# Dense products of the 64-wide passes: the second tile of a pair on partitions 64 to 127, products of the two tiles in turn

### What is the reference?

```python
# layer 0, three times:   agg = segment_sum(edge_weight[:, None] * (h @ W[i])[src], dst)
# layer 1, three times:   agg = segment_sum(norm[:, None] * (h @ W.T + b)[src], dst)   # 64 -> 128 -> 128 -> 64
# layer 2, once:          agg = segment_sum(feat_src[src], dst)
# layer 3, once:          attention over the edges, with an MLP of the edge attributes
```

### What does the change do?

In 64-wide passes the second tile of a pair is written to partitions 64 to 127 of its PSUM bank, where it was written to partitions 0 to 63. The two blocks of a job are multiplied together, when the second one is due: first half of the one, first half of the other, second half of the one, second half of the other. 128-wide passes and the rest of 71 columns are as before.

```diff
-        dense = [psum[:, 2 + x, :] for x in range(2)]
+        def dense(x, w):
+            first = x * D if w == D else 0
+            return psum[first:first + w, 2 + x, :]
...
-                    dve.tensor_tensor(to, dense[x][0:w, 0:cols], to, ALU.add).then_inc(dense_added, 1)
+                    dve.tensor_tensor(to, dense(x, w)[:, 0:cols], to, ALU.add).then_inc(dense_added, 1)
...
-                for j in range(2):
-                    last = pe.matmul(dense[x][0:w, 0:cols], t_ring(job % SLOTS, w)[:, j, :],
-                                     a_ring[:, e % SLOTS, j, 0:cols], start=job == 0 and j == 0,
+                def half(n, j):
+                    x, job = (n % 2, n // 2) if both else (0, n)
+                    return pe.matmul(dense(x, w)[:, 0:cols], t_ring(job % SLOTS, w)[:, j, :],
+                                     a_ring[:, n % SLOTS, j, 0:cols], start=job == 0 and j == 0,
                                      stop=job == JOBS - 1 and j == 1)
-                last.then_inc(dense_used, 1)
+
+                if w == D and both:
+                    if x == 1:
+                        for j in range(2):
+                            for n in (e - 1, e):
+                                last = half(n, j)
+                                if j == 1:
+                                    last.then_inc(dense_used, 1)
+                else:
+                    half(e, 0)
+                    half(e, 1).then_inc(dense_used, 1)
```

### What did one profiled run look like?

How to read it: one execution, slowest core, us unless ns; L and a number is a source line. 1 busy time by engine, 2 the same in 40 slices (tenths; PEclk the granted TensorE clock), 3 DMA queues, 4 the chain that set the end, 5 groups by cost and what they waited for, 6 DMA issues and landing times.

```text
span 16026.8 us, 281228 instructions
## 1 busy us (share of the span) xinstructions
PE 12511.8 (78%) x54826; PEld 6935.1 (43%) x54826; DVE 10490.6 (65%) x32727; ACT 3016.4 (19%) x4249; POOL 11438.3 (71%) x11204
## 2 busy tenths in 40 slices
PE   5654544468887888788888888886666668999998
PEld 3332333233343334444544453333222226777776
DVE  6655555556565556777676756676555556888888
ACT  0000000010001000333233323332222221222222
POOL 5777777767775777477767767775777774777775
PEclk9999999999987998899899979996555557999998
DMA  7811111146654665577677756664111114566664
GB/s 295 356 17 15 15 15 15 15 115 191 192 166 142 189 187 157 181 237 233 204 224 229 234 174 198 198 200 108 33 33 33 33 33 114 153 153 152 152 153 121
DMA packets 1508304, 2269.60 MB, mean 142 GB/s; under 512 B 728651, under 2 KB 932811, under 8 KB 1488940
## 3 DMA queue, kind: packets, MB, share of 16 engines
q1 hardware_dynamic: 1065744, 1740.76, 33.9%
q0 software_dynamic: 417280, 476.00, 15.0%
q10 hardware_dynamic: 24348, 42.84, 0.8%
HBM read 1926.62 MB, written 331.85 MB: 141 GB/s over the span
## 4 chain that ended last, share of the span: by engine, by line
PE 53%; DVE 14%; DMA 11%; issue 11%; POOL 6%; DVEq 4%; ACT 1%; POOLq 0%; SPq 0%; ACTq 0%
PE psum L1658 16%; PE psum L1642 11%; DMA a_d<-wide 9%; DVE wide L1236 7%; POOL ring L652 6%; PE psum L1818 4%; PE psum L1714 3%; PE psum L1717 3%; PE psum L1844 3%; PE psum L1833 3%; DVEq L1163 2%; PE psum L1721 2%; DVE agg L1160 2%; PE psum L1602 2%; DVE ring L1146 2%
## 5 line engine op out<-in xcount | busy, mean ns | idle before, releaser
L652 POOL DMA_INDIRECT ring<-table,idx x10592 | 10505.9, 992 | 3900.5 <-issue 2888.8
L1642 PE MATMUL psum<-ring 128*64 128x128 f32 (+1 forms) x17856 | 4240.5, 345 | 2621.1 <-issue 1017.6
L1160 DVE TENSOR_TENSOR agg<-psum,agg 64x128 f32 (+1 forms) x10592 | 3001.0, 283 | 3818.1 <-PE psum L1642 3439.3
L1642 PEld LDWEIGHTS psum<-ring 128*64 128x64 f32 (+1 forms) x17856 | 2493.5, 180 | 5085.2 <-issue 3508.1
L1658 PE MATMUL psum<-xn_flat,stage 128*64 128x512 f32 (+3 forms) x8820 | 4070.0, 588 | 8.6 <-DMA xn_flat<-a_d 5.4
L1146 DVE TENSOR_SCALAR ring<-iota,dst_l,weight 128x128 f32<-128x128 f32 x7264 | 2534.9, 350 | 748.6 <-issue 498.9
L1658 PEld LDWEIGHTS psum<-xn_flat,stage 128*64 128x64 f32 (+1 forms) x8820 | 1321.1, 172 | 1353.1 <-issue 1308.2
L1236 DVE RECIPROCAL wide<-wide 128x512 f32<-128x512 f32 x416 | 1389.8, 3341 | 0.7
L726 ACT COPY idx<-src_i 128x16 int32 (+1 forms) x558 | 112.9, 202 | 6662.2 <-PE psum L1642 6608.1
L1721 PE MATMUL psum<-hist_hi,stage 128*128 128x98 bf16 x3344 | 793.6, 243 | 407.2 <-DVE hist_hi L1285 393.8
L677 POOL DMA_INDIRECT a_d<-wide x544 | 880.5, 1619 | 171.7 <-issue 166.6
(11 more groups left out here) (249 smaller groups left out, 11778.8 us busy)
## 6 DMA issues: line engine op xcount, KB each, us to landing
xn_flat<-a_d SPq DMA_DIRECT2D x1960, 512.0 KB
a_d<-wide SPq DMA_DIRECT2D x9, 25088.0 KB, 176.1
ring<-table,idx POOLq DMA_INDIRECT x10592
wide<-in_dst_rows SPq DMA_DIRECT2D x208, 512.0 KB
stage<-table SPq DMA_DIRECT2D x490, 128.0 KB
wide<-w_table SPq DMA_DIRECT2D x1664, 32.0 KB
wide<-edge_d SPq DMA_DIRECT2D x208, 256.0 KB
wide<-mask_d SPq DMA_DIRECT2D x416, 128.0 KB
```

The source lines that it names most:

```text
L652: pool.indirect_dma_start(gathered[:, k, 0:PASS_WIDTH[q]], None, table, bass.IndirectOffsetOnAxis(ap=idx[:, x, k:k + 1], axis=0))\
L1160: dve.tensor_tensor(to, (window3[k % 2] if q == 7 else window[k % 4])[0:w], to, ALU.add).then_inc(added, 1)
L1642: pe.matmul(window[k % 4][0:w], gathered[:, k, 0:w], onehot[:, k % ONEHOTS, :], start=True, stop=True)\
```

### How fast was the old version?

| | |
|---|---|
| median of three | 16028.51 us (16019.68 to 16035.86) |
| profiled execution | 16028.67 us, its span 16026.8 us |
| busy share of the span | PE 78%, PEld 43%, DVE 65%, ACT 19%, POOL 71% |
| dense products 64 wide, 512 columns | 4704 records, 2354.4 us busy |
| dense products 128 wide, 512 columns | 3136 records, 1532.7 us busy |
| chunk sums of 64 wide passes | 13376 records, 3410.5 us busy |
| gathers by GpSimd | 10592, 10505.9 us busy |

### What did the forecast say?

In three 64-wide passes TensorE (at most 1.22 us per chunk) and gathers (one per 1.29 us) were taken to run neck and neck. Gains of about 95 us (waits) or 170 us (pace) led to 115 us: 15,915 us, range 15,840 to 16,050.

### Faster or slower?

The edit hardly moved the run time (-0.37%).

The kernel after the change takes 15962.95 us (median of 6 runs, 15961.89 to 15973.69) against 16025.51 us for the kernel before on the same chips (6 runs). The ratio is 0.9963, 95% interval 0.9953 to 0.9973: about 63 us faster.

A forecast was written before the change was run, and what follows sets the result against it.

The forecast's parts named there:

- The products overlap, eight in the time of five: 64-wide dense passes: a pair of blocks' eight products take about five places, 2.3 us for 3.7, on separate column halves.
- Little reaches the end, since the gathers have their own pace: 64-wide passes: TensorE falls to about 0.95 us per chunk, but GpSimd's gathers limit the gain, taken as 115 us.
- the forecast of 32 us per pass: 64-wide passes: 254 waits for TensorE shrink from 0.41 to 0.31 us, saving 32 us per pass of 1120 gathers.
- The upper bound of the gain, 170 us for three passes: 64-wide passes: gathers reach one per 1.24 us, saving 0.05 us on each of 1120 gathers in three passes.
- Three passes gain: All three 64-wide dense passes save alike, about 95 us in three from shorter waits.
- The price of a wait: GpSimd's gathers waiting for TensorE: 0.41 us each, expected to shrink to the 0.31 us of the others.
- The strongest way to slower: 64-wide passes: no overlap, or a falling clock, and 3.7 us bursts delay VectorE and gathers, 16,110 us; slower chance 0.19.
- The 128-wide passes stay: The 128-wide passes keep their time, with no gain or loss.

### Why was the prediction right in direction and where it missed?

The main cause: with the second tile on the other half of the array's columns, two dense blocks take the time of one (eight records in 1.87 us, where four took 1.86 us). In the 64-wide passes 1 and 2 that takes TensorE out of the gathers' way, and these passes end at GpSimd's own pace, 1412 and 1413 us for 1443 and 1453 us, 71 us together. In pass 5 it gained nothing (1466 to 1472 us), since the dense bursts that stand in the way there are those between the steps of a layer of the edge MLP, which follow one another in a loop; with the same bursts moved to where VectorE is at its reciprocal, pass 5 ended in 1401 us. (A block is four records, one tile's share of a job; a burst is what is multiplied back to back; a pass is measured from its first to its last gather.) Forecast were 15,915 us, measured 15,963 us; the whole gain forecast was 115 us.

- **The products overlap, eight in the time of five.** Right, and better than said: in the time of four. With the products of the two tiles in turn but both tiles on one half of the columns a pair took 3.6 us and the kernel 16,319 us; with the second tile on the other half but no alternation passes 1 and 2 gained only 17 and 27 us. So it takes both, and the half is what makes it a gain. The Trainium skill, TensorE: Matmul & The Clock Gate, Part 3, gives 2.38 times for three column tiles. The Trainium skill, TensorEngine Tiling (Array Packing), Theoretical Speedup, gives up to 2 times for a dimension of at most 64. The trace agrees with the second: 2.0 times with two tiles, in float32.
- **Little reaches the end, since the gathers have their own pace.** Right. The waits for TensorE in pass 1 fell from 0.41 to 0.305 us each, as priced, and the forecast of 32 us per pass stands beside 31 and 40 us. With most of the dense work left out passes 1 and 2 came to 1408 and 1407 us, so only 4 to 5 us were left to TensorE. The upper bound of the gain, 170 us for three passes, went by a pace of 1.24 us that was read too low: 161 gathers in a window of 200 us count those that lie across its edges. From its first gather at 11,166.06 us to its last at 13,253.11 us pass 6 starts one per 1.255 us. Passes 1 and 2 now start one per 1.261 and 1.262 us, so they have nearly reached that pace.
- **Three passes gain.** This step failed, and it is most of what the forecast was off by. The price of a wait was read in pass 1 and multiplied by three; pass 5 has the edge MLP beside it, and its waits were never looked at. It goes round a loop, once per layer of the MLP: TensorE multiplies, ScalarE squares, TensorE multiplies again, ScalarE takes the root, VectorE takes the reciprocal and then adds the windows of the sums (a window is the block of 128 nodes that a sum goes to), and TensorE needs free windows for the sums that stand ahead of its next product. So TensorE waits for windows that VectorE empties behind a reciprocal of 3.34 us. These waits rose from 103.5 to 256.9 us in 1200 us: what the shorter bursts freed beside the reciprocal went into waiting. A layer's loop kept its length: from 9750 to 10,750 us there are 76 reciprocals before and 77 after, some 13 us each. TensorE's lines of the layer's products in that stretch, before and then after (count, busy us, mean ns, idle time ahead):

```profile
L1717 PE MATMUL psum<-wide,blk 128*128 128x512 f32 x154 | 90.6, 671 | 12.8 <-ACT wide L798 12.6 <-issue 0.2
L1714 PE MATMUL psum<-wide,mlp 6*128 6x512 f32 x76 | 47.1, 701 | 0.0
```

```profile
L1731 PE MATMUL psum<-wide,blk 128*128 128x512 f32 x152 | 115.3, 850 | 19.3 <-ACT wide L801 18.9 <-issue 0.4
L1728 PE MATMUL psum<-wide,mlp 6*128 6x512 f32 x76 | 54.5, 802 | 0.0
```

  The layer's own products, which stand in the loop, became slower (671 to 850 ns, 701 to 802 ns), as the granted clock fell from 0.97 to 0.84 in pass 5. And the burst in the loop did not become shorter. In TensorE's timeline before the change single blocks stand there, at a granted clock of 0.54 and of 1.00:

```profile
10000.38 3.52 PE L1658 MATMUL psum<-xn_flat,stage 128*64 128x512 f32 x4
...
10014.84 1.93 PE L1658 MATMUL psum<-xn_flat,stage 128*64 128x512 f32 x4
```

  After it a pair of blocks stands there and took 3.0 to 3.4 us, as in

```profile
10020.26 0.90 PE L1645 MATMUL psum<-ring 128*64 128x128 f32 x4 [2.74 <-DVE agg L1163]
10021.08 1.34 PE L1728 MATMUL psum<-wide,mlp 128*128 128x512 f32 x2
10022.36 3.36 PE L1662 MATMUL psum<-xn_flat,stage 128*64 128x512 f32 x8
```

  of TensorE's timeline after the change: a wait of 2.74 us for a window, then the layer's product, then a burst at a granted clock of 0.56, most of it at the lower level (1.2 GHz), ahead of everything that the reciprocal needs next. With the bursts moved behind the fifth to seventh sum of a layer, beside the reciprocal, pass 5 took 1401 us and the kernel 15,884.65 us, with all of its work and a mean clock little higher (0.84 to 0.89 for 0.82 to 0.86). The layer's products were short again in that kernel (704 ns for 802), but their length alone does not hold pass 5: with most of the dense work left out they took 968 to 1128 ns, and the pass took 1401 us. How much of the 6 us is the slower products and how much the burst, and what a burst in the loop would cost at the full clock, was not measured.
- **Another theory fell on the way.** That the reciprocal ate what TensorE was freed of in pass 5 seemed shown when the changed kernel took 1403 us for that pass without most of the reciprocal. The kernel before with the same cut took 1400 us: it needed no shorter products. One cut that brings a pass to its floor does not prove that it was the only thing in the way.
- **The strongest way to slower.** If the products did not overlap, or the clock fell, bursts of 3.7 us were priced at 2% of the three passes, 16,110 us. Without the overlap they cost 123, 104 and 69 us, 6.8% of the passes, 16,319 us: the condition was well chosen, the price too low. The granted clock did fall, from 0.96 to 0.85 in pass 1, but at 0.52 and with little dense work left pass 1 was no slower; in pass 5 the fall bears on the loop, as said above.
- **The 128-wide passes stay.** Right: 1441 and 1441 us, 1459 and 1457 us.

### What carries over to other kernels?

Two products whose outputs take 64 partitions each should lie on different halves of PSUM's partitions and be neighbours in the program; pairing them on one half only makes longer bursts that hold up the other engines (1.85% slower here). Before such a gain is multiplied by the number of stages, look at each stage for what waits last in it: two of three similar passes gave what the waits in them promised, and the third gave nothing. Where the work of an engine stands in a loop with other engines, its place in the loop can be worth more than its length: the same products took 1654, 1472 or 1401 us for the pass, by where they stood.

### What did the runs show of the hardware that was not expected?

- The overlap is complete: eight float32 records of 512 columns, with eight weight loads, in 1.94 us on two halves against 1.93 us for four on one half, by the timelines. The records of the two halves start 6 ns apart, and the next two 0.43 us later, the step of single records before.
- It needs no twin: a dense product on partitions 64 to 127 started in the same instant as a chunk's sum on partitions 0 to 63, though the program does not alternate them. With the second tile put there and nothing else changed passes 1 and 2 took 17 and 27 us less.
- TensorE's granted clock fell as it had less to do (0.96 to 0.85 in pass 1, 0.52 with most dense work left out), and in passes 1 and 2, where the gathers set the pace, that cost nothing: 1412 and 1413 us at 0.85, 1408 and 1407 us at 0.52.
- Where nothing held it up, a gather of 128 rows cost GpSimd about 0.95 us and a gap of 0.305 us, whatever TensorE did: from 3500 to 4700 us 953 gathers started after the change, and 954 with most of the dense work left out.
